# Gathering and adding an expert's 288 rows in pieces of 128, 128 and 32 instead of three of 96

## The chip, the cores and the metric

The kernel runs on one core of a Trainium2 chip. The metric is device time in microseconds (us) of one execution. Five engines work beside each other, each through its own instruction list in order: TensorE (PE, matmuls; its weight loads are shown as PEld), VectorE (DVE), ScalarE (ACT), GpSimd (POOL) and SyncE (SP, here a queue that only issues DMAs). They wait for one another on semaphores.

## The reference

Sixteen images of 128 channels and 48 x 48 pixels go through two blocks. The first is a mixer: layer norm, four 32-channel state-space branches (a projection, a 3 x 3 depthwise convolution, a scan along the pixels, a gate), a squeeze-excite factor, a projection. The second, cut to what matters here, is a mixture of experts in which each expert chooses its tokens:

```python
B, S, D = (8, 2048, 128); E, DFF = (16, 128); CAPACITY = 2
k = Sx // num_experts * CAPACITY
logits = jnp.einsum('bsd,de->bse', x, gate_weight)
affinity = jax.nn.softmax(logits, axis=-1).transpose(0, 2, 1)
gating, index = jax.lax.top_k(affinity, k)
x_in = jnp.take_along_axis(x[:, None, :, :], index[..., None], axis=2)
h = jax.nn.gelu(jnp.einsum('bekd,edh->bekh', x_in, w1) + b1[None, :, None, :])
x_e = jnp.einsum('bekh,ehd->bekd', h, w2) + b2[None, :, None, :]
weighted = gating[..., None] * x_e
```

The weighted rows are then added to their tokens. Here an image has 2304 tokens and 16 experts, so each expert takes 288 tokens of every image: 16 x 16 x 288 = 73,728 rows are gathered and 73,728 are added. Each block adds its input to its result.

## The kernel before

The work is a pipeline over images. A `step(s)` does the mixer of image s, the search for the chosen tokens of image s-1 (every expert's 288th affinity, digit by digit, then the positions), the experts of image s-2, and the output of image s-3. Steps 4 to 13 are a loop that runs two steps a turn; the others are written out. One function, `step`, is the order of the work: every engine calls it with its own class of methods (`Gather` for POOL, `Sync` for SP, `Scalar`, `Vector`, `Tensor`), and does those that it has. So the order of the calls in `step` is the order of the instructions on every engine; it was laid out by hand or by a planner outside the file.

Around the change the path of one expert is this. POOL's `gather` (L910) reads the expert's rows (128 values and 16 affinities each) from `rows_dram` into one of four buffers `G`, in three indirect DMAs of 96 rows; the row numbers are a column of `IDX`. PE's `turn` (L1573) transposes the three pieces into PSUM bank 6; ACT's `turned` (L1051, L1052) copies them to `XG` and keeps the expert's own affinities in `GT`, which frees `G`. PE's `layer1` (L1580) is one matmul into bank 7, ACT's `before` adds the bias into `PH`, and `gelu` goes over four experts at a time. Four experts later PE's `layer2` (L1586, L1589) makes three 96-row pieces of the result in bank 6, DVE's `weigh` (L1382) multiplies them by `GT` into one of four buffers `Y`, and POOL's `scatter` (L924) adds them to `acc_dram` in three indirect DMAs of 96 rows, with the row numbers in `IDA`. A scatter first waits until all earlier ones have landed, because two experts may choose the same token:

```python
wait(pool, S["acc_added"], (img * E + e) * 48)
```

In `step` POOL's calls alternate: one gather, one scatter, sixteen of each per step.

The lists of row numbers come from SP's `store_slots`: it writes the table `IX` to DRAM (L852), waits for it, and reads it back (L860) into `LR` in six small DMAs, one 96-slot piece of eight experts each. PE transposes `LR` (L1567) and DVE's `columns` makes `IDX` and `IDA` (L1371 to L1374). Only then may the first gather of the next image start. SP's `stack` (L833) issues the twelve DMAs that lay out the convolution's input of a third of the image, and `store_acc` (L839) writes the tokens to `acc_dram`, once per image.

## Time and profile before

| | |
|---|---|
| median of 3 runs | 2826.2 us (2824.09 to 2828.84) |
| profiled execution, its own time | 2826.6 us |
| its span (first to last instruction) | 2823.7 us |
| busy PE / DVE / ACT / POOL | 71% / 66% / 49% / 69% |
| mean granted clock of PE | 0.831 of full |
| indirect DMAs on POOL | 768 gathers, 768 additions |

An instruction of POOL of the kind DMA_INDIRECT is busy while it makes the descriptors of its transfer; the transfer itself comes later and is not part of that time. "Issue" as a releaser means idle time in which the engine waited for nothing that the profile shows. In a timeline each row has the start, the duration, the engine, the line, and in brackets the idle time ahead of it with what ended it.

### The profile page before, as it was taken

To read this page: it belongs to the slowest core of one execution; us is meant where nothing else is said; L and a number is where in the kernel's file an instruction comes from. 1 tells how busy PE (TensorE), PEld (TensorE's weight loads), DVE (VectorE), ACT (ScalarE), POOL (GpSimd) and SP (SyncE) were. 2 spreads that over 40 slices of the span, in tenths; PEclk is the share of its full clock that TensorE was granted. 3 is DMA by queue.
4 is the path that set the end of the run, shared out by engine and by line. 5 is a ranking of instruction groups with operands and counts; after the bars stand their busy time and mean duration, and the time that the engine had idled before them with its cause. 6 is when DMAs were issued, how large, how long until landed. Compare 5 with 4: busy or idle time off the path is not lost.

```text
span 2823.7 us, 38455 instructions
## 1 busy us (share of the span) xinstructions
PE 2005.6 (71%) x11080; PEld 1149.2 (41%) x11080; DVE 1875.0 (66%) x4666; ACT 1371.5 (49%) x2324; POOL 1955.1 (69%) x1551
## 2 busy tenths in 40 slices
PE   3776777778787788777877877878868677744442
PEld 1232344444445354444444443434444444433221
DVE  1459696869687686859686877769686859562000
ACT  1434355645646464546555564646555645423110
POOL 0000267878787887888787878788788878777773
PEclk7888799989989798889888998989889988755555
DMA  3030415363635445363636354544536362434332
GB/s 108 23 87 0 122 25 126 54 152 54 143 65 112 96 85 102 71 138 62 146 54 153 55 123 85 104 84 85 123 66 142 54 153 39 99 41 83 41 63 47
DMA packets 284644, 244.67 MB, mean 87 GB/s; under 512 B 52368, under 2 KB 251264, under 8 KB 282112
## 3 DMA queue, kind: packets, MB, share of 16 engines
q0 software_dynamic: 110592, 80.31, 22.7%
q1 hardware_dynamic: 173824, 161.62, 19.4%
q8 instruction: 105, 1.72, 0.3%
q14 instruction: 123, 1.01, 0.1%
HBM read 83.71 MB, written 99.09 MB: 65 GB/s over the span
## 4 chain that ended last, share of the span: by engine, by line
POOL 31%; issue 23%; PE 17%; DMA 9%; DVE 8%; SPq 5%; ACT 5%; POOLq 0%; DVEq 0%; ACTq 0%
POOL acc_dram L924 22%; POOL G L910 10%; PE psum L1421 6%; DMA acc_dram<-Y,IDA 5%; SPq L833 4%; PE psum L1395 4%; DMA G<-rows_dram,IDX 3%; DVE hots L1290 2%; PE psum L1589 2%; PE psum L1580 1%; PE psum L1431 1%; PE psum L1573 1%; DVE XS L1200 1%; PE psum L1586 1%; ACT RS L946 1%
## 5 line engine op out<-in xcount | busy, mean ns | idle before, releaser
L924 POOL DMA_INDIRECT acc_dram<-Y,IDA x768 | 1159.9, 1510 | 285.4 <-issue 246.2
L910 POOL DMA_INDIRECT G<-rows_dram,IDX x768 | 789.7, 1028 | 558.4 <-issue 525.3
L1290 DVE TENSOR_SCALAR_CACHE_REDUCE hots<-A,cand 96x384 f32<-96x384 f32 x720 | 401.4, 605 | 16.4 <-ACT A L1035 10.1
L1382 DVE TENSOR_TENSOR Y<-psum,GT 96x384 f32<-96x384 f32 x256 | 140.9, 550 | 389.4 <-PE psum L1589 282.7
L1573 PE MATMUL psum<-m_all,G 96*128 96x96 f32 x768 | 132.7, 289 | 313.8 <-DMA G<-rows_dram,IDX 275.7
L1051 ACT ACTIVATE XG<-psum 128x288 f32<-128x288 f32 x256 | 103.9, 406 | 390.5 <-PE psum L1573 382.7
L1395 PE MATMUL psum<-U,m_all 128*128 128x384 f32 x576 | 250.3, 565 | 37.4 <-DVE DH L1146 15.5
L1056 ACT ACTIVATE PH<-psum,b1s 128x288 f32<-128x288 f32 x256 | 126.9, 496 | 278.8 <-PE psum L1580 278.6
L1589 PE MATMUL psum<-w2s,PH 128*96 128x128 f32 x1536 | 261.5, 317 | 0.0
L1589 PEld LDWEIGHTS psum<-w2s,PH 128*96 128x96 f32 x1536 | 246.7, 199 | 28.1 <-issue 22.2
L1573 PEld LDWEIGHTS psum<-m_all,G 96*128 96x128 f32 x768 | 84.4, 158 | 420.7 <-issue 344.0
L1395 PE MATMUL psum<-SQ,m_all 128*128 128x384 f32 x576 | 228.7, 522 | 22.5 <-ACT SQ L952 13.5
L1580 PE MATMUL psum<-XG,w1s 128*128 128x288 f32 x512 | 211.5, 500 | 29.7 <-ACT XG L1051 19.4
L1421 PE MATMUL psum<-stack,wconv 96*32 96x384 f32 x1536 | 199.3, 626 | 41.2 <-DMA stack<-XS 21.8
L946 ACT ACTIVATE RS<-psum,v_all 128x768 f32<-128x768 f32 x144 | 129.4, 898 | 85.7 <-PE psum L1395 85.4
L1395 PEld LDWEIGHTS psum<-U,m_all 128*128 128x128 f32 x576 | 116.8, 216 | 117.8 <-DVE DH L1146 24.5
L952 ACT ACTIVATE SQ<-psum 128x768 f32<-128x768 f32 x144 | 114.1, 802 | 88.9 <-PE psum L1395 87.5
L1586 PE MATMUL psum<-b2p,pick 80*96 80x384 bf16 x256 | 103.9, 406 | 64.1 <-DVE Y L1382 35.0
L1395 PEld LDWEIGHTS psum<-SQ,m_all 128*128 128x128 f32 x576 | 106.4, 199 | 90.7 <-ACT SQ L952 30.5
L1067 ACT ACTIVATE OT<-psum 128x384 f32<-128x384 f32 x96 | 46.8, 488 | 175.8 <-PE psum L1597 174.6
L1580 PEld LDWEIGHTS psum<-XG,w1s 128*128 128x128 f32 x512 | 95.8, 223 | 86.6 <-issue 36.2
L949 ACT ACTIVATE RS<-RS 128x768 f32<-128x768 f32 x144 | 121.4, 843 | 4.5
(173 smaller groups left out, 3991.7 us busy)
## 6 DMA issues: line engine op xcount, KB each, us to landing
stack<-XS SPq DMA_DIRECT2D x384, 100.0 KB
rows_dram<-XT SPq DMA_DIRECT2D x16, 1296.0 KB
X<-in_x SPq DMA_DIRECT2D x16, 1152.0 KB, 6.2
acc_dram<-XT SPq DMA_DIRECT2D x16, 1152.0 KB, 6.1
FT<-acc_dram SPq DMA_DIRECT2D x96, 192.0 KB
out<-OT SPq DMA_DIRECT2D x96, 192.0 KB
G<-rows_dram,IDX POOLq DMA_INDIRECT x768
acc_dram<-Y,IDA POOLq DMA_INDIRECT x768
```

The source lines that it names most:

```text
L910: nc.gpsimd.indirect_dma_start(G[e % NG][:, c, :], None, rows_dram[of], bass.IndirectOffsetOnAxis(IDX[of][:, col:col + 1], 0)).then_inc(ga ...
L924: nc.gpsimd.indirect_dma_start(acc_dram, bass.IndirectOffsetOnAxis(IDA[of][:, col:col + 1], 0), Y[e % NY][:, c, :], None, compute_op=ALU.a ...
L946: nc.scalar.activation(halves(RS[t % 2][:]), slot(psum, ps), ACT.Ln, bias=V[eps], scale=scale).then_inc(S[ln], 1)
L1056: nc.scalar.activation(PH[:, j % NH, :], bank7[:, 0:CAP], ACT.Identity, bias=b1s[:, j:j + 1]).then_inc(S["bank7_clear"], 1)
L1290: last = v.tensor_scalar((GT1, EQ1, P1)[i], A[:], cand[:, i + 1:i + 2].bitcast(F32), 0.0, ALU.is_ge, ALU.add, accum_out=cnt[:, i:i + 1])
L1382: v.tensor_tensor(Y[e % NY][:], bank6[0:CHUNK, 0:3 * C].rearrange("p (c n) -> p c n", c=3), GT[:, e % NH, :].unsqueeze(2).to_broadcast([CH ...
L1395: last = mm(psum[:, 2 * ps + a, 0:CH], weights, src[:, at + a * CH:at + (a + 1) * CH], start=True, stop=True)
L1421: last = mm(psum[32 * k:32 * k + 32, 2 * t + a, 0:CH], wconv[:, k, dx, :], in_order(k, img, a), start=(dx == 0), stop=(dx == 2))
L1573: last = nc.tensor.transpose(bank6[:, c * CHUNK:(c + 1) * CHUNK], G[j % NG][:, c, 0:C], M["IDENT"][0:CHUNK, 0:CHUNK])
L1580: mm(bank7[:, 0:CAP], w1s[:, j, :], XG[j % 2][:], start=True, stop=True).then_inc(S["bank7_pe"], 1)
L1586: mm(bank6[0:CHUNK, 0:3 * C], pick[:, e:e + 1].to_broadcast([80, CHUNK]), b2p[:].unsqueeze(1).to_broadcast([80, 3, C]), start=True, stop=F ...
L1589: last = mm(bank6[0:CHUNK, c * C:(c + 1) * C], PH[:, e % NH, c * CHUNK:(c + 1) * CHUNK], w2s[:, e, :], start=False, stop=(c == 2))
```

## The change

Each expert's 288 slots are split into 128, 128 and 32 instead of 96, 96 and 96. A gather is two indirect DMAs of 128 rows (L941 of the new file). The 32 remaining slots of four experts lie together in one list of 128 and are gathered by one DMA into a new buffer `GM` with every fourth expert (L946). That makes 36 gathers per image instead of 48. An addition stays three indirect DMAs, of 128, 128 and 32 rows (L960, L963). `GM` gets a transpose and a copy of its own (`turn_mixed`, `turned_mixed`), `layer1` gets a second matmul of 32 columns, `layer2` a second bias matmul, `weigh` and the copy to `GT` are two instructions each. `LR` is read back in ten DMAs instead of six. The order of the calls in `step` is new nearly everywhere; the alternation of gathers and scatters is kept. The core of the diff:

```diff
-CHUNK = CAP // 3
+FULL = 128
+SHORT = CAP - 2 * FULL
+MIXED, SHORTS = 2 * E, 2 * E + E // 4
+LISTS = SHORTS + E
...
+    def turn_mixed(n):
+        if stream:
+            k_mixed[n] = eng.bank6()
+            eng.turn_mixed(s, n, k_mixed[n])
+
+    def turned_mixed(n):
+        if stream:
+            eng.turned_mixed(s, n, k_mixed[n])
...
-    def gelu(n):
+    def gelu(n, after):
         if stream:
-            eng.gelu(s, n, k_first[4 * n + 3])
+            eng.gelu(s, n, k_first[after])
...
-    G = [sb(f"G{i}", [CHUNK, 3, RW]) for i in range(NG)]
-    GT = sb("GT", [CHUNK, NH, 3])
-    XG = [sb(f"XG{i}", [128, CAP]) for i in range(2)]
+    G = [sb(f"G{i}", [FULL, 2, RW]) for i in range(NG)]
+    GM = [sb(f"GM{i}", [4 * SHORT, RW]) for i in range(2)]
+    GT = sb("GT", [FULL, NH, 3])
+    XG = [sb(f"XG{i}", [128, 2 * FULL]) for i in range(2)]
+    XM = [sb(f"XM{i}", [128, 4 * SHORT]) for i in range(2)]
     PH = sb("PH", [128, NH, CAP])
-    Y = [sb(f"Y{i}", [CHUNK, 3, C]) for i in range(NY)]
+    Y = [sb(f"Y{i}", [FULL, 3, C]) for i in range(NY)]
...
+    q.store_rows(s, par)
...
+    q.store_slots(s, kg)
...
+    f.stack(nxt, other, 1)
...
-                    for c in range(3):
-                        row, col = grp * 24 + c * EG, grp * EG * RD + c * (RD // 3)
+                    for c in range(2):
+                        row, col = (grp * 2 + c) * EG, grp * EG * RD + c * 8
                         sp.dma_start(LR[row:row + EG, :].rearrange("e (q r) -> e q r", q=QD),
-                                     own[:, :, col:col + RD // 3]).then_inc(S["slots_loaded"], 16)
+                                     own[:, :, col:col + 8]).then_inc(S["slots_loaded"], 16)
+                    row, col = SHORTS + grp * EG, grp * EG * RD + 16
+                    sp.dma_start(LR[row:row + EG, 0:SHORT].rearrange("e (q r) -> e q r", q=QD),
+                                 own[:, :, col:col + 2]).then_inc(S["slots_loaded"], 16)
+                    for h in range(2):
+                        row = MIXED + grp * 2 + h
+                        sp.dma_start(LR[row:row + 1, :].rearrange("o (e q r) -> o e q r", e=4, q=QD),
+                                     own[4 * h:4 * h + 4, :, col:col + 2].unsqueeze(0)).then_inc(S["slots_loaded"], 16)
 
             def fetch(self, s, n, k):
...
-                for c in range(3):
-                    col = e // EG * 24 + c * EG + e % EG
+                for c in range(2):
+                    col = (e // EG * 2 + c) * EG + e % EG
                     nc.gpsimd.indirect_dma_start(G[e % NG][:, c, :], None, rows_dram[of],
                                                  bass.IndirectOffsetOnAxis(IDX[of][:, col:col + 1], 0)).then_inc(
                                                      gathered[e % NG], 16)
+                if e % 4 == 0:
+                    col = MIXED + e // 4
+                    nc.gpsimd.indirect_dma_start(GM[e // 4 % 2][:], None, rows_dram[of],
+                                                 bass.IndirectOffsetOnAxis(IDX[of][:, col:col + 1], 0)).then_inc(
+                                                     mixed[e // 4 % 2], 16)
 
             def scatter(self, s, par, j, k):
 
...
-                for c in range(3):
-                    col = e // EG * 24 + c * EG + e % EG
+                for c in range(2):
+                    col = (e // EG * 2 + c) * EG + e % EG
                     nc.gpsimd.indirect_dma_start(acc_dram, bass.IndirectOffsetOnAxis(IDA[of][:, col:col + 1], 0),
                                                  Y[e % NY][:, c, :], None, compute_op=ALU.add).then_inc(S["acc_added"], 16)
+                col = SHORTS + e
+                nc.gpsimd.indirect_dma_start(acc_dram, bass.IndirectOffsetOnAxis(IDA[of][0:SHORT, col:col + 1], 0),
+                                             Y[e % NY][0:SHORT, 2, :], None, compute_op=ALU.add).then_inc(S["acc_added"], 16)
 
         image_steps(Gather())
...
+            def turned_mixed(self, s, n, k):
+                act.wait_ge(S["bank6_pe"], k)
+                nc.scalar.activation(XM[n % 2][:], bank6[:, 0:4 * SHORT], ACT.Copy).then_inc(S["bank6_clear"], 1)
+
             def turned(self, s, j, k):
                 act.wait_ge(S["bank6_pe"], k)
-                nc.scalar.activation(XG[j % 2][:], bank6[:, 0:CAP], ACT.Copy).then_inc(S["bank6_clear"], 1)
-                nc.scalar.activation(GT[:, j % NH, :], G[j % NG][:, :, C + j], ACT.Copy).then_inc(S["kept"], 1)
+                nc.scalar.activation(XG[j % 2][:], bank6[:, 0:2 * FULL], ACT.Copy).then_inc(S["bank6_clear"], 1)
+                own = GM[j // 4 % 2][j % 4 * SHORT:(j % 4 + 1) * SHORT, C + j:C + j + 1]
+                nc.scalar.activation(GT[0:SHORT, j % NH, 2:3], own, ACT.Copy)
+                nc.scalar.activation(GT[:, j % NH, 0:2], G[j % NG][:, :, C + j], ACT.Copy).then_inc(S["kept"], 1)
...
-                v.tensor_scalar(IDX[1 - par][:], bank7[0:CHUNK, 0:48], float(L // 2), None, ALU.add)
-                v.tensor_scalar(IDA[1 - par][:], bank7[0:CHUNK, 0:48], base[:], None, ALU.add).then_inc(S["bank7_clear"], 1)
+                v.tensor_scalar(IDX[1 - par][:], bank7[:, 0:SHORTS], float(L // 2), None, ALU.add)
+                v.tensor_scalar(IDA[1 - par][:], bank7[:, 0:LISTS], base[:], None, ALU.add).then_inc(S["bank7_clear"], 1)
...
-                v.tensor_tensor(Y[e % NY][:], bank6[0:CHUNK, 0:3 * C].rearrange("p (c n) -> p c n", c=3),
-                                GT[:, e % NH, :].unsqueeze(2).to_broadcast([CHUNK, 3, C]),
-                                ALU.mult).then_inc(S["bank6_clear"], 1)
+                v.tensor_tensor(Y[e % NY][:, 0:2, :], bank6[:, 0:2 * C].rearrange("p (c n) -> p c n", c=2),
+                                GT[:, e % NH, 0:2].unsqueeze(2).to_broadcast([FULL, 2, C]), ALU.mult)
+                v.tensor_tensor(Y[e % NY][0:SHORT, 2, :], bank6[0:SHORT, 2 * C:3 * C],
+                                GT[0:SHORT, e % NH, 2:3].to_broadcast([SHORT, C]), ALU.mult).then_inc(S["bank6_clear"], 1)
...
-                    if t < 2:
-                        wait(pe, S["xt"], s * TH + (t + 2 - TH))
+                    wait(pe, S["xt"], s * TH + (-1, 0, -2)[t])
...
+            def turn_mixed(self, s, n, k):
+                wait(pe, S["bank6_clear"], k - 1)
+                wait(pe, mixed[n % 2], (s - 2) * 32 + (n // 2 + 1) * 16)
+                nc.tensor.transpose(bank6[:, 0:4 * SHORT], GM[n % 2][:, 0:C], M["IDENT"]).then_inc(S["bank6_pe"], 1)
 
             def turn(self, s, j, k):
                 wait(pe, S["bank6_clear"], k - 1)
-                wait(pe, gathered[j % NG], (s - 2) * (E // NG * 48) + (j // NG + 1) * 48)
-                for c in range(3):
-                    last = nc.tensor.transpose(bank6[:, c * CHUNK:(c + 1) * CHUNK], G[j % NG][:, c, 0:C],
-                                               M["IDENT"][0:CHUNK, 0:CHUNK])
+                wait(pe, gathered[j % NG], (s - 2) * (E // NG * 32) + (j // NG + 1) * 32)
+                for c in range(2):
+                    last = nc.tensor.transpose(bank6[:, c * FULL:(c + 1) * FULL], G[j % NG][:, c, 0:C], M["IDENT"])
                 last.then_inc(S["bank6_pe"], 1)
 
             def layer1(self, s, j, k, turned):
                 wait(pe, S["bank7_clear"], k - 1)
                 pe.wait_ge(S["bank6_clear"], turned)
-                mm(bank7[:, 0:CAP], w1s[:, j, :], XG[j % 2][:], start=True, stop=True).then_inc(S["bank7_pe"], 1)
+                mm(bank7[:, 0:2 * FULL], w1s[:, j, :], XG[j % 2][:], start=True, stop=True)
+                mm(bank7[:, 2 * FULL:CAP], w1s[:, j, :], XM[j // 4 % 2][:, j % 4 * SHORT:(j % 4 + 1) * SHORT],
+                   start=True, stop=True).then_inc(S["bank7_pe"], 1)
 
             def layer2(self, s, j, k):
                 e = (j - 4) % E
                 wait(pe, S["bank6_clear"], k - 1)
                 wait(pe, S["gelu"], (s - 2) * 4 + j // 4)
-                mm(bank6[0:CHUNK, 0:3 * C], pick[:, e:e + 1].to_broadcast([80, CHUNK]),
-                   b2p[:].unsqueeze(1).to_broadcast([80, 3, C]), start=True, stop=False)
-                for c in range(3):
-                    last = mm(bank6[0:CHUNK, c * C:(c + 1) * C], PH[:, e % NH, c * CHUNK:(c + 1) * CHUNK], w2s[:, e, :],
-                              start=False, stop=(c == 2))
-                last.then_inc(S["bank6_pe"], 1)
+                mm(bank6[:, 0:2 * C], pick[:, e:e + 1].to_broadcast([80, FULL]),
+                   b2p[:].unsqueeze(1).to_broadcast([80, 2, C]), start=True, stop=False)
+                for c in range(2):
+                    mm(bank6[:, c * C:(c + 1) * C], PH[:, e % NH, c * FULL:(c + 1) * FULL], w2s[:, e, :],
+                       start=False, stop=(c == 1))
+                mm(bank6[0:SHORT, 2 * C:3 * C], pick[:, e:e + 1].to_broadcast([80, SHORT]), b2p[:], start=True, stop=False)
+                mm(bank6[0:SHORT, 2 * C:3 * C], PH[:, e % NH, 2 * FULL:CAP], w2s[:, e, :],
+                   start=False, stop=True).then_inc(S["bank6_pe"], 1)
```

On POOL, where the experts of one image end and those of the next begin (G and GM are the gather buffers, Y the buffers of weighted rows, IDX and IDA the lists of row numbers; x3 means three in a row), before:

```order
L910 DMA G0<-rows_dram1,IDX1 96x144 x3
L924 DMA acc_dram<-Y2,IDA0 36864x128 x3
L910 DMA G1<-rows_dram1,IDX1 96x144 x3
L924 DMA acc_dram<-Y3,IDA0 36864x128 x3
L910 DMA G2<-rows_dram1,IDX1 96x144 x3
```

and after, in the same place:

```order
L941 DMA G0<-rows_dram1,IDX1 128x144 x2
L946 DMA GM0<-rows_dram1,IDX1 128x144
L960 DMA acc_dram<-Y2,IDA0 36864x128 x2
L963 DMA acc_dram<-Y2,IDA0 36864x128
L941 DMA G1<-rows_dram1,IDX1 128x144 x2
L960 DMA acc_dram<-Y3,IDA0 36864x128 x2
L963 DMA acc_dram<-Y3,IDA0 36864x128
L941 DMA G2<-rows_dram1,IDX1 128x144 x2
```

Between two experts' additions there are now two gathers, and three only with every fourth expert.

On SP, at the end of a step (stack0, stack1, DH and DU hold the three thirds of the convolution's input, OT is the output, FT the fetched result), before:

```order
L833 DMA stack0<-XS0 32x800 x12
L875 DMA out<-OT1 128x384
L870 DMA FT1<-acc_dram 128x3x128
L846 DMA rows_dram0<-XT 128x18x144
L833 DMA stack1<-XS0 32x800 x12
L852 DMA slots_dram<-IX 128x288
L860 DMA LR<-slots_dram 8x16x6 x6
L839 DMA acc_dram<-XT 128x18x128
L833 DMA DH<-XS0 32x800 x2
```

and after:

```order
L906 DMA out<-OT1 128x384
L901 DMA FT1<-acc_dram 128x3x128
L870 DMA rows_dram0<-XT 128x18x144
L876 DMA slots_dram<-IX 128x288
L884 DMA LR<-slots_dram 8x16x8 x2
L887 DMA LR<-slots_dram 8x16x2
L891 DMA LR<-slots_dram 1x64x2 x2
L884 DMA LR<-slots_dram 8x16x8 x2
L887 DMA LR<-slots_dram 8x16x2
L891 DMA LR<-slots_dram 1x64x2 x2
L857 DMA stack1<-XS0 32x800 x12
L863 DMA acc_dram<-XT 128x18x128
```

The store and the reading of the slot table now stand ahead of the twelve DMAs of stack1; those of DH and DU have moved up to the place behind stack0.

On PE, at the beginning of a step, where expert 0 is turned and goes through its first layer and an older expert through its second (XG and XM are the turned rows, PH the hidden rows, stack0, stack1, DH and DU inputs of the convolution), before:

```order
L1573 MATMUL psum<-m_all,G0 128x96 x3
L1449 MATMUL psum<-se1,m_all 128x1
L1421 MATMUL psum<-stack0,wconv 32x384 x4
L1538 MATMUL psum<-cnt,sums 96x11
L1421 MATMUL psum<-stack1,wconv 32x384 x4
L1580 MATMUL psum<-XG0,w1s 128x288
L1586 MATMUL psum<-b2p,pick 96x384
L1589 MATMUL psum<-w2s,PH 96x128 x3
```

and after:

```order
L1623 MATMUL psum<-m_all,G0 128x128 x2
L1466 MATMUL psum<-DH,wconv 32x384 x2
L1466 MATMUL psum<-DU,wconv 32x384 x2
L1494 MATMUL psum<-se1,m_all 128x1
L1466 MATMUL psum<-stack1,wconv 32x384 x4
L1583 MATMUL psum<-cnt,sums 96x11
L1637 MATMUL psum<-b2p,pick 128x256
L1640 MATMUL psum<-w2s,PH 128x128 x2
L1642 MATMUL psum<-b2p,pick 32x128
L1643 MATMUL psum<-w2s,PH 32x128
L1629 MATMUL psum<-XG0,w1s 128x256
L1630 MATMUL psum<-XM0,w1s 128x32
```

An expert has nine matmuls here instead of eight, and the transpose of `GM`, once for four experts, comes some instructions earlier.

## Rows read from the trace of the kernel before

**Rows 1.** The page: busy time, share of the span and instructions of each engine.
```profile
PE 2005.6 (71%) x11080; PEld 1149.2 (41%) x11080; DVE 1875.0 (66%) x4666; ACT 1371.5 (49%) x2324; POOL 1955.1 (69%) x1551
```
**Rows 2.** Groups by form, POOL: busy us, mean ns | idle us before, with releasers.
```profile
L924 POOL DMA_INDIRECT acc_dram<-Y,IDA x768 | 1159.9, 1510 | 285.4 <-issue 246.2 <-DMA acc_dram<-Y,IDA 27.7 <-DVE Y L1382 7.9
L910 POOL DMA_INDIRECT G<-rows_dram,IDX x768 | 789.7, 1028 | 558.4 <-issue 525.3 <-ACT GT L1052 19.3 <-DMA acc_dram<-Y,IDA 9.7
```
**Rows 3.** Waits of POOL: total us, times, longest us.
```profile
POOL G L910 <- issue: 525.3, 722, 305.6
```
**Rows 4.** By tile, POOL: duration ns min/median/max, first and last start us.
```profile
L910 POOL DMA_INDIRECT G<-rows_dram,IDX x768: 914/956/3014, 311.8 to 2748.8; - x192
L924 POOL DMA_INDIRECT acc_dram<-Y,IDA x768: 1403/1441/3873, 367.4 to 2798.1; - x192
```
**Rows 5.** Timeline of POOL in the middle of the run, one scatter and its neighbours.
```profile
1572.59 0.92 POOL L910 DMA_INDIRECT G<-rows_dram,IDX  x1 [0.30 <-issue]
1573.81 1.47 POOL L924 DMA_INDIRECT acc_dram<-Y,IDA  x1 [0.30 <-issue]
...
1577.33 1.41 POOL L924 DMA_INDIRECT acc_dram<-Y,IDA  x1 [0.30 <-issue]
1579.05 0.96 POOL L910 DMA_INDIRECT G<-rows_dram,IDX  x1 [0.31 <-issue]
```
**Rows 6.** By line, SP: the DMA that ends each image's step (three stretches).
```profile
L839 SPq DMA_DIRECT2D acc_dram<-XT x2: 412/416/420, 171.9 to 308.6; - x2
L839 SPq DMA_DIRECT2D acc_dram<-XT x2: 411/416/420, 308.6 to 455.3; - x2
L839 SPq DMA_DIRECT2D acc_dram<-XT x13: 405/417/418, 613.5 to 2457.9; - x13
```
**Rows 7.** Windows: length, busy us (x) of PE, PEld, DVE, ACT, POOL, clock, DMA, GB/s.
```profile
171.90:308.60 136.70, 92.11 (x473) 43.74 (x465) 107.91 (x271) 58.76 (x83) 0.00 (x0) 0.81 0.21 56
308.60:455.30 146.70, 111.86 (x633) 59.69 (x634) 114.08 (x286) 78.71 (x133) 87.03 (x73) 0.88 0.36 78
1534.80:1690.40 155.60, 117.97 (x687) 68.07 (x687) 114.95 (x283) 84.25 (x143) 123.28 (x96) 0.89 0.47 97
2470.00:2750.00 280.00, 126.74 (x468) 86.89 (x468) 72.39 (x230) 66.92 (x144) 221.52 (x186) 0.52 0.36 57
```
**Rows 8.** Timeline of POOL at the end, where no gathers are left.
```profile
2757.57 1.42 POOL L924 DMA_INDIRECT acc_dram<-Y,IDA  x1 [2.62 <-DMA acc_dram<-Y,IDA]
...
2764.99 1.40 POOL L924 DMA_INDIRECT acc_dram<-Y,IDA  x1 [2.57 <-DVE Y L1382]
```
**Rows 9.** Groups by form, other engines: instructions that the change touches or resembles.
```profile
L1589 PE MATMUL psum<-w2s,PH 128*96 128x128 f32 x1536 | 261.5, 317 | 0.0
L1580 PE MATMUL psum<-XG,w1s 128*128 128x288 f32 x512 | 211.5, 500 | 29.7 <-ACT XG L1051 19.4 <-ACT PH L1056 5.4 <-DVE over L1301 3.5
L1382 DVE TENSOR_TENSOR Y<-psum,GT 96x384 f32<-96x384 f32 x256 | 140.9, 550 | 389.4 <-PE psum L1589 282.7 <-DMA acc_dram<-Y,IDA 105.2
L1573 PE MATMUL psum<-m_all,G 96*128 96x96 f32 x768 | 132.7, 289 | 313.8 <-DMA G<-rows_dram,IDX 275.7 <-DVE Y L1382 36.7 <-ACT OT L1067 0.7
L1586 PE MATMUL psum<-b2p,pick 80*96 80x384 bf16 x256 | 103.9, 406 | 64.1 <-DVE Y L1382 35.0 <-ACT XG L1051 23.0 <-ACT PH L1062 6.0
L1525 PE MATMUL psum<-gatec,X 128*128 128x16 f32 x576 | 90.2, 235 | 0.0
L1052 ACT ACTIVATE GT<-G 96x3 f32<-96x3 f32 x256 | 50.1, 196 | 0.0
```
**Rows 10.** Timeline, end of a step: SP's queue, DVE on the slot table, POOL's next image.
```profile
1517.91 11.55 SPq L833 DMA_DIRECT2D stack<-XS  x12
1529.81 0.37 SPq L852 DMA_DIRECT2D slots_dram<-IX  x1
1531.97 2.65 SPq L860 DMA_DIRECT2D LR<-slots_dram  x6
...
1522.69 0.46 DVE L1366 TENSOR_TENSOR IX<-psum,IX 128x288 f32<-128x288 f32 x1 [2.05 <-PE psum L1560]
...
1536.82 0.15 DVE L1374 TENSOR_SCALAR base<-base 96x1 f32<-96x1 f32 x1
...
1540.62 0.96 POOL L910 DMA_INDIRECT G<-rows_dram,IDX  x1 [0.30 <-issue]
```

555 lines of the change are left out of this document (281 added, 274 removed).

## The prediction

> **What bounds the kernel now.** I read the page first. No engine is busy more than 71% of the span, and POOL with 69% is not even the first [rows 1]: by shares nothing is the bound. So the next view is the groups of POOL, with what ended the idle time before each. Nearly all of that idle time is "issue", which means that POOL waited for nothing [rows 2], and 305.6 us of it is the one stretch before the first gather [rows 3]. The timeline shows what the rest is: 0.30 us between any two indirect DMAs, one like the other [rows 5]. Add it up. POOL's first gather starts at 311.8, its last addition at 2798.1 and ends 1.4 later [rows 4]: 2487.7 us. Busy in it are 1159.9 + 789.7 = 1949.6 [rows 2], and 1535 gaps of 0.30 are 460.5. Only 77.6 us are left in which POOL really waits. From its first gather on POOL is the bound, and the page's 69% hides it, since a gap of 0.30 us is not counted as busy and the first 312 us have no expert in them.
>
> An image costs POOL, by the medians [rows 4], 48 x (0.956 + 0.30) = 60.3 us of gathers and 48 x (1.441 + 0.30) = 83.6 us of additions, 143.9 in all. The images follow each other in (2457.9 - 613.5) / 12 = 153.7 us [rows 6]. The 9.8 between is mostly instructions that last longer than the median: the means are 0.072 and 0.069 above it [rows 2, 4], 48 x 0.141 = 6.8.
>
> **What the other engines could do without POOL.** Two stretches show it, early in the run. The image from 171.9 to 308.6 has no experts at all and takes 136.7. The next has gathers and first layers but POOL busy only 87 us of 146.7 [rows 6, 7]. So the other engines do not go much below 146.7 with experts, at least in the old order. In a full image they have holes: PE is busy 118.0 of 155.6, DVE 115.0 [rows 7].
>
> **The change: gathers.** Twelve instructions per image go (48 to 36), the rows stay 4608. What a gather costs by the instruction and what by the row, this trace can't say: all have 96 rows. The bounds are: all of it by the row, 0.956 / 96 = 10.0 ns, so 128 rows take 1.275 and the image saves 60.3 - 36 x 1.575 = 3.6; or none by the row, and the image saves 12 x 1.256 = 15.1. Nothing here excludes a price that grows faster than the rows; above 1.375 us per 128 rows the change would lose on POOL. My value comes from the nearest pair of rows. An addition of 96 rows differs from a gather of 96 rows in having each row also read the sum that it adds to, and takes 1.441 - 0.956 = 0.485 longer [rows 4], 5.05 ns per row. I take this as the price of a row in a gather too: 128 rows take 0.956 + 32 x 0.00505 = 1.118, the image 36 x 1.418 = 51.0. That is 9.2 us less per image.
>
> The Trainium skill, page "DMA: Bandwidth & Descriptors", section "Anatomy of one DMA — SWDGE (gpsimd) path", calls the generation of descriptors small and says that many can be emitted before their cost shows. By that rule the upper bound, 15.1, would hold; the 0.485 us by which equal row counts differ [rows 4] agrees with it only in part.
>
> **Additions.** They stay 48 per image with 4608 rows. With any price that is so much an instruction plus so much a row they cost the same: 32 x (1.441 + 0.162) + 16 x (1.441 - 0.323) = 69.2 = 48 x 1.441. I take 0. If a short one is no cheaper and a long one dearer, 32 x 0.162 = 5.2 per image is lost; if rows cost nothing it is 0 again.
>
> **A wait that gets nearer.** An addition waits until the one before has landed. Without a gather between them that takes 2.62 us from the end of the one to the start of the next [rows 8]. Before, three gathers fill 3 x 0.956 + 4 x 0.30 = 4.07; now two fill 2 x 1.118 + 3 x 0.30 = 3.14, for 12 of 16 experts. Landings between 3.14 and 4.07 were hidden and now show, at most 12 x 0.93 = 11.2 per image. Those over 4.07 were few (27.7 us in all, of which six of 2.6 stand at the end [rows 2, 8]), and the last piece is now a third as long, so I take less than 2.5 us, which the next point hides.
>
> **PE, ACT, DVE.** Per expert PE gets one more matmul in the first layer (two passes; the nearest are those of 16 columns, 0.235 each) and one more bias matmul (at most 0.406): up to 0.88, 14 us per image. The transposes are about even, 48 x 0.289 against 36 x 0.289 x 128/96. DVE's product becomes two, somewhere between 0.05 and 0.55 more, ACT gets one more copy of 0.196 [rows 9]; some 3 us per image each. PE's holes (37.6 us per image [rows 7]) hide this; if they don't, it is the third rival.
>
> **SP.** Ten DMAs instead of six read the slot table: 4 x 2.65 / 6 = 1.8 us more [rows 10]. But the table's store no longer stands behind twelve convolution DMAs. Before, the table was ready at 1522.69 + 0.46 and its store went out at 1529.81 [rows 10]: 6.7 us of queueing go, and the lists come about 4.9 earlier. That is needed: they were ready at 1536.97 and used at 1540.62. What is now queued behind them is stack1, needed a few convolutions into the next step. I take 0 in the run, and 1.8 once, ahead of the first gather.
>
> **The sum.** POOL alone allows 153.7 - 9.2 = 144.5 per image. The other engines allow about 146.7; I take 147.0. The 13 images from 455.3 to 2457.9 [rows 6] gain 6.7 each: 87 us. In the tail only the experts are left: 186 indirect DMAs in 280 us are 31 experts [rows 7], with 9.2 / 16 = 0.58 each: 18 us. Before the first gather +2. So -87 - 18 + 2 = -103, from 2826.6 us of the profiled execution (span 2823.7) to 2724. The median of the three runs, 2826.2, is the same within 0.4. Through the bounds of the gather's price the forecast's own range is 2690 to 2760.
>
> **Rivals.**
> First, rows are the price. POOL saves 3.6 per image, 13 x 3.6 + 31 x 0.23 - 2 = 52 us: 2775. For it: 1.441 to 0.956 is 3 to 2, and so are the ends of a row (two reads and a write against a read and a write). Against it: an instruction that reads its list must cost something by itself.
>
> Second, instructions are the price. POOL falls to 138.6 per image and the other engines set the pace, between 136.7 and 146.7; at 141.7 it is 13 x 12.0 + 31 x 0.94 - 2 = 183: 2644. For it: a gap and a start per instruction; against it the 0.485.
> The page named above would side with this one.
>
> Third, slower: PE's list becomes the bound. The stretch of 146.7 lacks four of sixteen second layers, 4 x (6 x 0.317 + 0.406) = 9.2, and the change adds up to 14. With all 23.2 on the path an image takes 169.9, with half of it 158.3: 13 x 4.6 - 18 + 2 = +44, 2870. It decides once more than 7.0 of the 23.2 is not hidden. For it: PE goes strictly in order, one PSUM bank is handed to and fro 42 times per image instead of 38. Against it: PE waits 275.7 us for gathers [rows 9] and idles 37.6 per image.
>
> Fourth, nothing gained: the landings fill what the gathers give back (9.2 of the at most 11.2), 2826.
>
> **Chances.** Forecast 0.52, rows 0.20, instructions 0.12, nothing 0.03, slower 0.13. A change under 0.2% (5.7 us) can't be told from none. So faster 0.84, same 0.03, slower 0.13. The range 2640 to 2800 holds the first three and leaves out about 0.17.
>
> **What would show it.** In the profile after: 576 gathers of 1.1 us (1.28 would be the first rival, 0.96 the second), additions with two medians near 1.60 and 1.12; 0.30 us gaps still between nearly all of them; `store_acc` 147 apart (154 or more: the third rival, with POOL's idle time ended by PE, ACT or DVE instead of "issue"); in the tail 0.58 us less per expert. If POOL's waits for landed additions pass 40 us in all, I misjudged the landing. A 128-row gather above 1.375 us would make the whole prediction wrong.

## The result, and the profile after

| | before | after |
|---|---|---|
| median | 2825.1 us (10 runs, 2822.1 to 2828.8) | 2797.8 us (8 runs, 2782.5 to 2816.2) |
| ratio after / before | | 0.9914, 95% interval 0.9882 to 0.9946 |
| profiled execution, own time / span | 2826.6 / 2823.7 us | 2786.4 / 2784.6 us |

The change makes the kernel 27 us faster; 101 were forecast. The profiled execution is one of the faster ones, so what follows accounts for its 39 us of span.

The page of the changed kernel, busy time of each engine, beside [rows 1]:

```profile
PE 2071.4 (74%) x11656; PEld 1220.6 (44%) x11656; DVE 1898.6 (68%) x4922; ACT 1442.0 (52%) x2644; POOL 1844.7 (66%) x1359
```

POOL has 192 instructions and 110 us less, all others have more. Its groups by form (busy us, mean ns | idle us before, with releasers) answer to [rows 2]:

```profile
L960 POOL DMA_INDIRECT acc_dram<-Y,IDA x512 | 858.7, 1677 | 276.6 <-issue 165.4 <-DVE Y L1429 73.3 <-DMA acc_dram<-Y,IDA 33.9
L941 POOL DMA_INDIRECT G<-rows_dram,IDX x512 | 549.7, 1074 | 544.5 <-DVE base L1419 321.3 <-issue 111.0 <-ACT GT L1097 72.2
L963 POOL DMA_INDIRECT acc_dram<-Y,IDA x256 | 364.3, 1423 | 78.0 <-issue 75.6 <-ACT XG L1094 2.1 <-DVE Y L1429 0.3
L946 POOL DMA_INDIRECT GM<-rows_dram,IDX x64 | 66.5, 1039 | 19.5 <-issue 19.5
```

Two waits have grown: 73.3 us for DVE's product `Y` (7.9 before), and 72.2 us that the view puts down to ACT's copy `GT` (19.3 before). That second name misleads. In the loop the wait stands ahead of the first gather of an image. One example, and two rows of POOL's waits in the window from 630 to 2440 us (total us, times, longest):

```profile
1697.01 1.03 POOL L941 DMA_INDIRECT G<-rows_dram,IDX  x1 [3.46 <-ACT GT L1097]
```
```profile
POOL G L941 <- ACT GT L1097: 42.7, 11, 6.2
POOL G L941 <- DVE base L1419: 9.3, 2, 6.4
```

By the code this gather waits for the new lists (`indexed`, which DVE's `columns` raises with its last operation, L1419), for the rows store, which in the example had landed at 1686.49, and for the buffer of expert 12 of the image before. The `GT` copy that ends 0.4 us ahead of it is that of expert 15, which it does not need; `columns` ended 1.0 us ahead of it, and nearly the same, 0.9 us, lies between the two where the view names DVE. So both rows, 52.0 us together, are a wait for the lists but for 0.6, and only some 30 of the 72.2 us, all but 0.6 of them in the first image, are a wait for a buffer. Before, no first gather in this window waited longer than the 0.3 us of any gap. By tile, with minimum, median and maximum in ns, beside [rows 4]:

```profile
L941 POOL DMA_INDIRECT G<-rows_dram,IDX x512: 946/1031/3212, 318.2 to 2713.1; - x171
L946 POOL DMA_INDIRECT GM<-rows_dram,IDX x64: 940/945/2054, 321.0 to 2689.0; - x64
L960 POOL DMA_INDIRECT acc_dram<-Y,IDA x512: 1553/1619/4197, 383.3 to 2760.7; - x171
L963 POOL DMA_INDIRECT acc_dram<-Y,IDA x256: 1331/1337/4207, 389.7 to 2762.5; - x128
```

Where the time went shows in the store that ends each step, the first three rows of [rows 6]. After, by line, for the first two stores and for the third to the last:

```profile
L863 SPq DMA_DIRECT2D acc_dram<-XT x2: 509/510/512, 180.9 to 323.8; - x2
...
L863 SPq DMA_DIRECT2D acc_dram<-XT x14: 410/450/623, 478.7 to 2443.6; - x14
```

So the sum of the prediction can be filled in with what was measured:

| part of the span | before | after | difference | forecast |
|---|---|---|---|---|
| up to the third store (head) | 455.3 | 478.7 | +23.4 | +2 |
| 13 images, third to last store | 2002.6 (154.0 each) | 1964.9 (151.1 each) | -37.7 | -87 |
| behind the last store (tail) | 365.8 | 341.0 | -24.8 | -18 |
| sum | | | -39.1 | -103 |

The loop gave 2.9 us an image, not 6.7, and the head took 23. Of the 37.7 us only 14 lie in the ten steps in the middle (153.7 each before, 152.3 after); the other 24 come from the first of the 13 and the last two. Did POOL's list not get shorter? It did. Windows of the middle of the run (length, busy us (x) of PE, PEld, DVE, ACT, POOL, clock, DMA share, GB/s), before and after:

```profile
630.00:2440.00 1810.00, 1412.57 (x8100) 811.55 (x8091) 1375.97 (x3411) 994.98 (x1693) 1449.12 (x1128) 0.88 0.47 96
```
```profile
630.00:2440.00 1810.00, 1472.62 (x8682) 877.68 (x8681) 1405.64 (x3635) 1058.72 (x1958) 1381.78 (x1003) 0.90 0.48 97
```

I call "POOL's need" of an image its busy time plus 0.30 us per instruction, the gap that stands between any two [rows 5]. Before: (1449.12 + 1128 x 0.30) / (1810 / 154.0) = 152.1 of a step of 154.0. After: (1381.78 + 1003 x 0.30) / (1810 / 151.1) = 140.5 of 151.1. POOL needs 11.6 less, 2.4 more than forecast, and now waits 10.6 us an image, 4.3 of them (52.0 in twelve images) for the lists. It is not the only bound any more.

The end of a step shows one thing that is late. The table `IX` is ready at 1676.41 + 0.46. Timeline of SP's queue, PE and DVE after, beside [rows 10]:

```profile
1676.41 0.46 DVE L1411 TENSOR_TENSOR IX<-psum,IX 128x288 f32<-128x288 f32 x1 [2.51 <-PE psum L1605]
...
1678.47 0.39 SPq L870 DMA_DIRECT2D rows_dram<-XT  x1
1679.21 3.77 SPq L876 DMA_DIRECT2D slots_dram<-IX  x1
1687.20 0.81 SPq L884 DMA_DIRECT2D LR<-slots_dram  x2
...
1691.77 1.51 SPq L891 DMA_DIRECT2D LR<-slots_dram  x2
1693.33 3.76 SPq L857 DMA_DIRECT2D stack<-XS  x6
...
1694.84 0.48 PE L1612 MATMUL psum<-m_all,LR 128*128 128x128 f32 x1 [6.75 <-DMA LR<-slots_dram]
1695.45 0.20 DVE L1416 TENSOR_SCALAR IDX<-psum 128x36 uint32<-128x36 f32 x1 [5.59 <-PE psum L1612]
```

The slots store stands directly behind the 1296 KB store of the rows; the reads, which wait for it to land, start 8.0 us after its issue (1679.21 to 1687.20), against 2.2 before [rows 10]. From `IX` to `IDX` it is 1695.45 - 1676.87 = 18.6 us; before, the same two events are 1523.15 and 1536.41, 13.3. In this image the lists do not come 4.9 us earlier, as I wrote, but 5.3 later, and PE, DVE and POOL stand still for them. It is no typical image of the kernel before: over the twelve images whose first gather lies in the window, `IX` to `IDX` took 9.4 to 13.3 us before (11.3 on the mean) and 17.7 to 22.4 after (19.3). On the mean the lists are 8.0 us later.

### The profile page after: what moved, and what is told of

It reads as the page before. It is cut to its first block, busy times and chain, and to the rows that moved or that the text cites. A ratio compares the mean times of both kernels' runs of the same rounds, so it can differ in the third digit from the quotient of the medians.

```text
span 2784.6 us, 40284 instructions
## 1 busy us (share of the span) xinstructions
PE 2071.4 (74%) x11656; PEld 1220.6 (44%) x11656; DVE 1898.6 (68%) x4922; ACT 1442.0 (52%) x2644; POOL 1844.7 (66%) x1359
## 3 DMA queue, kind: packets, MB, share of 16 engines
q0 software_dynamic: 104448, 80.30, 22.4%
## 4 chain that ended last, share of the span: by engine, by line
PE 20%; issue 17%; POOL 16%; DMA 13%; DVE 12%; ACT 7%; SPq 4%; POOLq 0%; DVEq 0%; ACTq 0%
POOL acc_dram L960 9%; DMA acc_dram<-Y,IDA 8%; PE psum L1441 6%; POOL G L941 5%; PE psum L1466 3%; SPq L857 3%; DMA G<-rows_dram,IDX 2%; DVE XS L1245 2%; DVE hots L1335 2%; POOL acc_dram L963 2%; DMA slots_dram<-IX 2%; ACT hots L1085 1%; DVE XS L1247 1%; PE psum L1629 1%; PE psum L1569 1%
## 5 line engine op out<-in xcount | busy, mean ns | idle before, releaser
L960 POOL DMA_INDIRECT acc_dram<-Y,IDA x512 | 858.7, 1677 | 276.6 <-issue 165.4
L941 POOL DMA_INDIRECT G<-rows_dram,IDX x512 | 549.7, 1074 | 544.5 <-DVE base L1419 321.3
L963 POOL DMA_INDIRECT acc_dram<-Y,IDA x256 | 364.3, 1423 | 78.0 <-issue 75.6
L1094 ACT ACTIVATE XG<-psum 128x256 f32<-128x256 f32 x256 | 97.3, 380 | 404.4 <-PE psum L1623 403.2
L1427 DVE TENSOR_TENSOR Y<-psum,GT 128x256 f32<-128x256 f32 x256 | 107.2, 419 | 255.4 <-PE psum L1643 201.2
L1441 PE MATMUL psum<-SQ,m_all 128*128 128x384 f32 x576 | 245.0, 552 | 36.1 <-ACT RS L985 14.5
L1623 PE MATMUL psum<-m_all,G 128*128 128x128 f32 x512 | 123.3, 328 | 149.3 <-DMA G<-rows_dram,IDX 130.6
L1629 PE MATMUL psum<-XG,w1s 128*128 128x256 f32 x512 | 197.3, 472 | 48.9 <-DVE over L1346 22.1
L1640 PE MATMUL psum<-w2s,PH 128*128 128x128 f32 x1024 | 180.7, 306 | 0.0
L1640 PEld LDWEIGHTS psum<-w2s,PH 128*128 128x128 f32 x1024 | 159.1, 221 | 8.6 <-issue 8.1
L1623 PEld LDWEIGHTS psum<-m_all,G 128*128 128x128 f32 x512 | 63.2, 164 | 217.7 <-issue 186.2
L991 ACT ACTIVATE SQ<-psum 128x768 f32<-128x768 f32 x144 | 114.5, 796 | 70.5 <-PE psum L1441 67.8
L1629 PEld LDWEIGHTS psum<-XG,w1s 128*128 128x128 f32 x512 | 95.4, 221 | 109.2 <-issue 33.9
L1466 PE MATMUL psum<-DH,wconv 96*32 96x384 f32 x384 | 97.0, 559 | 42.5 <-DMA DU<-XS 32.2
L1630 PEld LDWEIGHTS psum<-XM,w1s 128*128 128x128 f32 x512 | 115.9, 226 | 21.2
```

Of the source, the lines that this page charges most:

```text
L941: nc.gpsimd.indirect_dma_start(G[e % NG][:, c, :], None, rows_dram[of], bass.IndirectOffsetOnAxis(IDX[of][:, col:col + 1], 0)).then_inc(ga ...
L960: nc.gpsimd.indirect_dma_start(acc_dram, bass.IndirectOffsetOnAxis(IDA[of][:, col:col + 1], 0), Y[e % NY][:, c, :], None, compute_op=ALU.a ...
L963: nc.gpsimd.indirect_dma_start(acc_dram, bass.IndirectOffsetOnAxis(IDA[of][0:SHORT, col:col + 1], 0), Y[e % NY][0:SHORT, 2, :], None, comp ...
L1441: last = mm(psum[:, 2 * ps + a, 0:CH], weights, src[:, at + a * CH:at + (a + 1) * CH], start=True, stop=True)
L1466: last = mm(psum[32 * k:32 * k + 32, 2 * t + a, 0:CH], wconv[:, k, dx, :], in_order(k, img, a), start=(dx == 0), stop=(dx == 2))
L1623: last = nc.tensor.transpose(bank6[:, c * FULL:(c + 1) * FULL], G[j % NG][:, c, 0:C], M["IDENT"])
```

## The experiments

All ratios are against the kernel before, run on the same chip beside it. "Step" is the mean of 13 intervals as in the table above, "need" POOL's need; these two and the third store are those of one profiled execution, whose own time stands beside them. Where that lies off the median, so does the step: 13 us of time are 1 us of step if they all lie in the loop. (The expectations take the mean of ten intervals in the middle, by which before is 153.7 and after 152.3, and put the changed kernel's need at 138.6; by the rows above it is 140.5.)

| run | median us | ratio, 95% interval | profiled us | third store | step | need |
|---|---|---|---|---|---|---|
| changed kernel | 2797.8 | 0.9914 (0.9882-0.9946) | 2786.4 | 478.7 | 151.1 | 140.5 |
| before_less_4 | 2759.7 | 0.9753 (0.9731-0.9776) | 2761.0 | 456.2 | 150.1 | 144.8 |
| before_less_2 | 2717.5 | 0.9610 (0.9589-0.9631) | 2707.7 | 455.5 | 147.7 | 138.5 |
| before_no_third | 2667.0 | 0.9427 (0.9412-0.9441) | 2648.5 | 455.2 | 145.7 | 126.2 |
| after_less_2 | 2697.6 | 0.9542 (0.9513-0.9571) | 2699.2 | 477.0 | 146.7 | 127.4 |
| no_short_add | 2664.4 | 0.9420 (0.9386-0.9454) | 2669.2 | 474.4 | 146.3 | 114.5 |
| pieces_alone | 2817.3 | 0.9962 (0.9950-0.9974) | 2799.6 | 465.4 | 153.0 | 142.3 |
| slots_ahead | 2771.4 | 0.9811 (0.9769-0.9854) | 2764.9 | 476.4 | 149.5 | 141.1 |
| ahead_and_head | 2772.6 | 0.9791 (0.9764-0.9817) | 2773.5 | 477.6 | 150.4 | 140.9 |
| ahead_eight | 2770.9 | 0.9788 (0.9755-0.9821) | 2784.0 | 475.8 | 151.2 | 141.6 |
| ahead_less_2 | 2671.3 | 0.9445 (0.9413-0.9476) | 2675.0 | 476.1 | 145.1 | 127.6 |
| slots_split | 2827.0 | 0.9999 (0.9985-1.0012) | 2828.7 | 469.0 | 155.1 | 140.9 |
| slots_behind_stack | 2846.0 | 1.0064 (1.0038-1.0090) | 2851.0 | 467.5 | 156.9 | 141.6 |
| lists_first | 2812.1 | 0.9943 (0.9926-0.9959) | 2825.9 | 483.1 | 154.0 | 141.4 |
| six_reads | 2796.9 | 0.9903 (0.9880-0.9926) | 2795.8 | 473.3 | 152.3 | 141.2 |
| fewer_short | 2805.8 | 0.9936 (0.9916-0.9957) | 2806.1 | 480.2 | 152.5 | 141.5 |
| fewer_all | 2790.9 | 0.9857 (0.9820-0.9895) | 2795.1 | 473.3 | 152.3 | 141.4 |
| fewer_all_ahead | 2780.6 | 0.9846 (0.9816-0.9877) | 2764.0 | 476.5 | 149.3 | 141.2 |

### What do the new gathers and additions cost POOL?

The gathers stand in the profile after. For the additions one run cuts the second addition of an expert to 16, 64, 96 or 112 rows (its other rows are left out of the result). The edit in short:

```diff
-                for c in range(2):
+                (second addition, by e % 4:)
+                IDA[of][0:16 | 0:64 | 0:96 | 0:112, col:col + 1], Y[e % NY][0:16 | 0:64 | 0:96 | 0:112, 1, :]
```

> The changed kernel with the second addition of an expert cut to 16, 64, 96 or 112 rows in turn (the other rows of it are not added): what an addition costs by its rows. By the prediction's price, 0.96 us an instruction and 5.05 ns a row: 1.04, 1.28, 1.44, 1.52. If the instruction is nearly all below 96 rows, as 1.337 for 32 rows suggests: 1.31, 1.39, 1.44, 1.53.

Tiles of this run, in the order of 16, 32, 64, 96, 112 and 128 rows (minimum/median/maximum ns):

```profile
L962 POOL DMA_INDIRECT acc_dram<-Y,IDA x64: 1302/1324/2164, 387.2 to 2723.1; - x64
...
L970 POOL DMA_INDIRECT acc_dram<-Y,IDA x256: 1315/1337/4298, 388.8 to 2746.4; - x128
...
L964 POOL DMA_INDIRECT acc_dram<-Y,IDA x64: 1422/1422/2678, 397.0 to 2730.1; - x64
...
L966 POOL DMA_INDIRECT acc_dram<-Y,IDA x64: 1442/1456/2679, 406.3 to 2737.4; - x64
...
L968 POOL DMA_INDIRECT acc_dram<-Y,IDA x64: 1476/1476/4057, 416.3 to 2744.7; - x64
...
L959 POOL DMA_INDIRECT acc_dram<-Y,IDA x256: 1562/1627/4197, 382.7 to 2742.8; - x128
```

From 16 to 112 rows an addition grows by 0.152 us, 1.6 ns a row. The 128 rows take 0.151 more, but not all of that is the price of the last 16: in this run they are the first addition of an expert, and the place counts. In the kernel before, the medians of an expert's first, second and third addition of 96 rows each are 1.464, 1.438 and 1.412 us; in the changed kernel the first of 128 rows takes 1.625 and the second 1.581. In the second place, then, the last 16 rows add 0.105. The instruction is nearly the whole price. So a third of the rows costs 1.337 of 1.441 us, and the full pieces cost 1.619: 32 x 1.619 + 16 x 1.337 - 48 x 1.441 = +4.0 us an image. The gathers give 48 x 1.256 - 32 x 1.331 - 4 x 1.245 = 12.7. The two together, -8.7, are near the -9.2 of the forecast, out of two terms that were each off by 4. By the means of the groups instead of the medians it is +3.9 and -14.4, -10.5 together, which is nearer to the 11.6 by which the need fell.

### What follows when only POOL's list is shorter?

In the next three runs the additions of third pieces are left out (their part of the result with them), of one expert in four or in two or of all: POOL's list alone changes. (The counts that others wait for are lowered to match, here and below.)

```diff
-                for c in range(3):
+                for c in range(3 if e % 4 else 2):     # before_less_4; e % 2 in before_less_2; range(2) in before_no_third
```

> The kernel before without the third addition of one expert in four, so part of the result is left out. Pieces and order are the old ones; only POOL's list is shorter: 4 x (1.44 + 0.30) = 7.0 us an image, from the 152.5 that POOL needs (its busy time and its gaps of 0.3) to 145.5, near the 144.5 that my prediction reckoned for the change. Theory M (the step takes the larger of what POOL needs and what the others allow, 147.4 by the run without any third addition; this is how the prediction's sum was made): 13 x 6.3 = 82 us in the loop and 31 x 0.43 = 13 us behind it, about 2730. Theory S (the two lists wait for one another at a few places in each step, so that with needs this near a step takes 3 to 4 us more than the larger): a step of 150 to 152, 13 x 2 to 4 = 26 to 50 us and 13 us, 2760 to 2790.

> The kernel before without the third addition of one expert in two, so part of the result is left out: 13.9 us of POOL's list an image less, which leaves 138.6, as much as the changed kernel has, with the old pieces and order on all other engines. Theory M: 147.4 a step, 82 us in the loop and 31 x 0.87 = 27 us behind it, about 2715. Theory S: 149 to 150 a step, 50 to 60 us and 27, 2740 to 2750. If it is a little above 2715, what the changed kernel has more (2798) is the price of its new pieces and order on the other engines and on SP, not of the shorter list of POOL.

> The kernel before without its third addition of each expert (a third of the rows is not added): 1.741 us per expert less on POOL, 27.9 per image, all else as it was. It shows what the other engines allow in the old order. If 146.7, as predicted: 13 x 6.7 + 31 x 1.7 = 140 us less, about 2685. If 150 or more: at most 13 x 3.7 + 53 = 101 less, 2725 or more. If POOL were still the bound: 16 x 25 less, about 2430.

The store that ends a step, third to last, in before_less_4, before_less_2 and before_no_third:

```profile
L839 SPq DMA_DIRECT2D acc_dram<-XT x14: 405/417/418, 456.2 to 2407.2; - x14
```
```profile
L839 SPq DMA_DIRECT2D acc_dram<-XT x14: 405/417/417, 455.5 to 2375.3; - x14
```
```profile
L839 SPq DMA_DIRECT2D acc_dram<-XT x14: 405/417/418, 455.2 to 2349.0; - x14
```

The step of before_no_third, 145.7, I call the floor: what the other engines allow. It comes from an execution 18.5 us under that run's median, so at the median it can be up to 1.4 us higher, and the expectations took 147.4. Theory M, the larger of two needs, which is how my sum was made, fails near the crossing: with a need of 144.8 and a floor of 145.7 the step is 150.1, and before_less_4 comes out at 2760, at the near end of S (2760 to 2790), where M had 2730. Further off it holds: before_less_2 is at 2717 (M: 2715, S: 2740 to 2750). That two in-order lists with nearly equal needs wait for one another at a few places in each step, and neither can make that up, is my reading of this; no run here takes such a wait away by itself.

These runs also tell what the old pieces and order do with the need of the changed kernel. Between 138.5 (2717.5) and 144.8 (2759.7), 140.5 gives, by a straight line, 2731 us and a step of 148.4. My forecast, 2724, is about that. The changed kernel has 67 us more by the medians; by the profiled executions it is some 62, of which 2.7 x 13 = 35 lie in the loop, 23 in the head and some 4 in the tail. This is what the new pieces and order cost beside POOL's list, which I had put at nothing.

The same from the changed kernel's side, without the 32-row additions of every second expert, or of all:

```diff
+                if e % 2 == 0:          # after_less_2; no_short_add: always
+                    return
                 col = SHORTS + e
```

> The changed kernel without the 32-row addition of one expert in two, so part of the result is left out: 8 x 1.63 = 13 us of POOL's list an image less, from 138.6 to 125.6; without all of them it was 148.7 a step and 2664. Theory M: 148.7 a step already, 13 x 3.6 = 47 us and 31 x 0.82 = 25 us less than the changed kernel, about 2725. Theory S: about 150.5 a step, 13 x 1.8 = 23 and 25, about 2750.

> The changed kernel without its 256 additions of 32 rows (their part of the result is left out), all else the same. This takes 1.34 + 0.30 us per expert off POOL, 26 us per image. Theory P: POOL is the bound, so the images come at least 15 us closer, 2540 to 2600 us. Theory Q: the images stay about 148 to 151 us apart, as other engines set the pace; only the tail of two images (30 experts, up to 1.6 us each) and the waits for landings gain: 2710 to 2750 us.

13 us of POOL an image bring 100 us, more than either theory had; before_less_2 brought 108 to the kernel before with 13.6. The next 13 bring 33 us and only 0.4 a step; most of the rest lies in the tail (22 us of the profiled spans). So POOL still sets much of the step. The floor of the other engines is not seen to have risen: 146.3 in the new order, from an execution 5 us over its median, against 145.7 in the old one, from one 18.5 under it.

### The late lists

```diff
# slots_ahead: store first, reads where store_slots stood
+    q.store_slots(s, kg)
     q.store_rows(s, par)
...
-    q.store_slots(s, kg)
+    q.load_slots(s)
# slots_behind_stack: f.stack(nxt, other, 1) ahead of q.store_slots(s, kg)
# slots_split: store in its place, f.stack(nxt, other, 1), then q.load_slots(s)
```

> Part of the new order undone: the twelve DMAs of stack1 are issued ahead of the slot table's store again. Theory Q (SP's queue is what holds the changed kernel at 151.2 us per image): SP now stands 8 us behind the table's store, because the 1.3 MB store of the rows was issued just ahead of it (store issued at 1679.21, landed about 1687.1), then 6.1 us in ten reads, and only then issues stack1. Undone, the store should land in 2 to 3 us and stack1 about 14 us earlier, while the lists come about as late as now; PE's wait for stack data (39.3 us of PE, 42.8 of its loads) should go, its wait for the lists (64.0 us in all) stay or grow by up to 2.7 us per image. So the time between the kernel before and the changed one, or 5 to 20 us under the changed one: 2778 to 2793 us. Theory P (POOL is still the bound, dearer 128-row additions ate the gain): no difference from the changed kernel, 2798.

> The table's store stays where the change put it, but SP issues stack1 before it waits for the store and reads the lists. Theory Q: stack1 comes 14 us earlier and the lists at about the same time as in the changed kernel, so PE's waits for stack data go and those for the lists (64.0 us) stay: 10 to 30 us under the changed kernel, about 2775 us. Theory P: 2798, as the changed kernel.

> The table's store is issued ahead of the rows' store instead of behind it; the reads of the lists and stack1 follow in the changed kernel's order. Theory Q: the store lands in 2 to 3 us instead of 7.9, the lists come about 5 us earlier, stack1 about 5 us earlier, PE waits 20 to 30 us for the lists in all instead of 64.0, and the time falls by 30 to 60 us, to 2740 to 2770 us. Theory P: 2798.

SP's queue at the end of a step in slots_ahead:

```profile
1658.86 0.34 SPq L877 DMA_DIRECT2D slots_dram<-IX  x1
1659.45 0.38 SPq L871 DMA_DIRECT2D rows_dram<-XT  x1
1663.19 1.52 SPq L887 DMA_DIRECT2D LR<-slots_dram  x2
```

The reads start 4.3 us after the store's issue instead of 8.0. That alone takes 26 us off the changed kernel, and the intervals of the two ratios lie apart. Making the lists later costs 29 and 48 us, where I had expected a gain from the earlier `stack`: that theory was wrong, it is the lists that are waited for. PE waits 37.1 us for `LR` in the changed kernel, 11.1 before, 93.2 in slots_behind_stack. (The expectations add the wait of the weight loads, much of which is the same time over again, and so have 64.0 and 21.8.) In slots_ahead PE still waits 37.1. What goes is POOL's wait for the lists ahead of the first gather of an image, 52.0 us in the window from 630 to 2440, of which this row is left:

```profile
POOL G L944 <- ACT GT L1100: 7.0, 4, 3.2
```

The mean from `IX` to `IDX` falls from 19.3 to 15.6 us with it. ahead_less_2 asks whether this hangs on POOL's list:

```diff
# slots_ahead with the lines of after_less_2
+                if e % 2 == 0:
+                    return
```

> The same with the slots store issued ahead of the rows store. If the late lists are a part of what the other engines allow (theory Q), the gain of issuing the store first stays or grows when POOL is relieved: 25 us or more below the run without it, 2695 to 2725. If the gain came from POOL's side (gathers and additions that start sooner after the lists are there), it goes when POOL has slack: within 10 us of the run without it.

The gain stays, 26 us, with 13 us an image taken off POOL. So it does not hang on how full POOL's list is; POOL's wait ahead of the first gathers of twelve images falls here too, from 49 to 14 us. The late lists cost the step time that a shorter list of POOL does not give back.

Is it the ten reads? six_reads drops the four that fill the mixed lists, ahead_eight makes them two, and lists_first puts store and reads ahead of the rows store:

```diff
# six_reads
-                    for h in range(2):
-                        row = MIXED + grp * 2 + h
...
# ahead_eight: slots_ahead with
+                    sp.dma_start(LR[row:row + 2, :].rearrange("o (e q r) -> o e q r", e=4, q=QD),
# lists_first
+    q.store_slots(s, kg)
+    q.load_slots(s)
     q.store_rows(s, par)
```

> The changed kernel without the four reads a step that fill the mixed lists, each of one partition; the mixed lists stay zero, so the mixed rows gathered are the wrong ones and part of the result is left out. It takes four issues of some 0.67 us, 2.7 us, from between the slots store and the turning of the lists, and as much from before the third stack. Theory Q (each us by which the lists come later costs the step some 0.3 to 0.4 us, as issuing them 4 us sooner gave back 26 us of 2797 and a later list cost 48): 2.7 x 0.35 x 16 = 15 us less than the changed kernel, about 2780. Theory O (the floor rose because of the extra small instructions on TensorE, ScalarE and VectorE): no change, 2790 to 2800.

> The slots store issued ahead of the rows store (2771 when tried), and the four one-partition reads of the mixed lists made two reads of two partitions each. The result is the reference's. Theory Q: two issues of 0.67 us fewer a step, 1.3 x 0.35 x 16 = 7 us: 2755 to 2770. Theory O: as with ten reads, 2768 to 2775.

> The changed kernel with the slots store and the ten reads of the lists both ahead of the rows store, which now comes some 10 us later; then the third stack. The result is the reference's. Theory Q: the lists land without the 1.3 MB store beside them, 2 to 4 us sooner than with the slots store alone put ahead (2771), so 2750 to 2771. The other way: the rows store becomes the late one, the copies of the next tokens (which wait for it) and the third stack behind it cost more than the lists give: 2785 to 2830.

No gain shows: 2797 with six reads, 2771 with eight. But the two runs don't decide it. The 7 us expected of ahead_eight are less than its interval (9 us to either side). And six_reads is no clean test: the lists do come 3.4 us sooner on the mean (15.9 us after `IX`, not 19.3), and POOL's wait for them falls from 52.0 to 14.5 us, but its mixed lists all name the same row, and PE now waits longer for the mixed gathers, in the window from 630 to 2440 first of the changed kernel and then of six_reads:

```profile
PE psum L1617 <- DMA GM<-rows_dram,IDX: 10.1, 10, 2.4
```
```profile
PE psum L1613 <- DMA GM<-rows_dram,IDX: 28.4, 20, 3.6
```

So my price of 0.35 us per us of lateness is neither confirmed nor refuted, and what the extra reads cost stays open; shown is the effect of the wait for the slots store. lists_first, 2812, does not show what earlier lists are worth either: its reads begin as soon as in slots_ahead (4.9 us after `IX` on the mean), but PE comes to the lists later (in the window it waits 76.2 us there for ACT), `IDX` is written 21.0 us after `IX`, and POOL's wait for the lists grows to 75 us. With the rows store behind everything, what waits for it costs more than the earlier reads give. slots_ahead has the better place, and with it a kernel that leaves nothing out and beats both: 0.981 of before. The two other versions with the store ahead agree (0.9791 and 0.9788).

### The pieces without the order, and the head

```diff
# pieces_alone: the old step, with ahead of each turn(4 * n)
+    turn_mixed(n)
+    turned_mixed(n)
```

> The new pieces (128, 128, 32, the mixed gather, ten reads of the lists) in the old order of the calls; each turn and copy of GM stands directly ahead of the turn of its first expert. Theory Q (what holds the images apart is how late the lists of row numbers come): the ten reads bring them 3.5 us later than before, which uses up the 3.6 us by which they were early, PE waits longer for the lists than before (21.8 us in all), and the images stay 151 to 154 us apart: 2790 to 2830 us. Theory O (the old order would have allowed 147, and the rest of the new order is what lost it): 146 to 148 us per image, 2720 to 2750.

In the old order the pieces give 11 us, with a step of 153.0 at a need of 142.3 (in an execution 18 us under the median, so the usual step is longer). By the ratios (0.9962 and 0.9914) the new order is worth another 14 us, though it lengthens the head: third store at 465.4 here, 455.3 before, 478.7 after. Of the 23 us, the pieces make 10 and the order 13, 8 of these in the first step, in which no expert runs (first store 172.5 here, 180.9 after). The first convolutions in PE's timeline after:

```profile
73.63 0.85 PE L1466 MATMUL psum<-DH,wconv 96*32 96x384 f32 x2 [32.25 <-DMA DU<-XS]
```

The new order begins a step with a convolution on the third whose twelve DMAs (into `DH` and `DU`) are the last issued at the start. One run issues them second:

```diff
-    for t in range(TH):
+    for t in (0, 2, 1):
         eng.stack(b, par, t)
```

> The slot table's store ahead of the rows' store, as in slots_ahead (2771), and in the first image the convolution's thirds are loaded in the order 0, 2, 1 instead of 0, 1, 2, since the new order begins with third 2. If the 9 us by which the first image's step became longer (171.9 before, 180.9 after) are the wait for the third twelve DMAs, 5 to 9 us go: 2762 to 2766. If they come from the rest of the new order: 2771.

PE then starts at 65.8, but the third store is no sooner (477.6 against 476.4 in slots_ahead). The wait was not what the head's 8 us hang on; what they hang on is open.

### Is it PE's list, or the small work on all engines?

```diff
# fewer_short: for three experts in four neither short matmul of layer 1 nor of layer 2
+                if j % 4:
+                    mm(bank7[:, 0:2 * FULL], w1s[:, j, :], XG[j % 2][:], start=True, stop=True).then_inc(S["bank7_pe"], 1)
+                    return
# fewer_all: also no short copy to GT on ACT, no short product on DVE, for three in four
```

> The changed kernel with the short matmuls of both layers (32 rows) issued for one expert in four only: 24 of 32 of the layer-1 short matmul, of the short bias matmul and of the short layer-2 matmul are left out in each image, so part of the result is left out. By the changed kernel's rows they are 12.3 us of TensorE's busy time an image (88.9, 111.7 and 62.1 us in all, three quarters, over 16). Theory O (TensorE's list carries the step, as my third rival had it): 5 to 12 us an image less, 2600 to 2720. Theory Q (the late lists and POOL's waits carry it, TensorE has slack): under 1.5 us an image, 2775 to 2800.

> The changed kernel with the small work of the short pieces left out for three experts in four on all three engines: TensorE's short matmuls (as in the run before), VectorE's short scaling (12 x 0.269 = 3.2 us an image) and ScalarE's short copy of the gates (12 x 0.197 = 2.4 us), so part of the result is left out. The lists, the gathers, the additions, the order and POOL's list stay. Theory W (the small work on the three engines together is what lifts the floor from the old pieces' 149.1 at this POOL need): the loop falls by 3 us a step, 40 to 60 us, 2740 to 2760. Theory R (it is not the engines' work but when the lists, gathers and scaled rows come in the step): under 1 us a step, 2780 to 2805.

> The same with the slots store issued ahead of the rows store. Theory W: 2715 to 2735, what the old pieces give at this POOL need (2717). Theory R: as the changed kernel with the store ahead, 2755 to 2775; what is then left to 2717 lies in the order (15 us in the first four steps alone) and in the pieces' waits.

In the middle window of fewer_all PE is busy less, 1408.77 against 1472.62:

```profile
630.00:2440.00 1810.00, 1408.77 (x7844) 810.41 (x7837) 1367.38 (x3468) 1006.98 (x1798) 1382.49 (x993) 0.87 0.47 96
```

Yet its step is 152.3, and 2791 us against 2798 is within the intervals (by the ratios it may be up to 16 us), where theory W had 40 to 60; PE's work turns into waits for gathers (107.9 us in this window, 57.4 in the changed kernel). The granted clock is 0.87 here and 0.90 in the changed kernel, but the matmuls hardly last longer (547 against 552 ns for one 128x384 form, 562 against 554 for the convolution's), so a slower clock doesn't explain the missing gain. Theory W falls: fewer_all_ahead, at 2780.6, is far from its 2715 to 2735 too. Theory O falls with fewer_short, which at 2805.8 is slower than the changed kernel, if anything. R, that the price lies in when lists, gathers and products come in the step, is what is left over; its range holds fewer_all, but fewer_all_ahead lies 6 us above it, and fewer_short 6 above what Q had.

## Why the prediction was wrong, step by step

**Right in sign, and in that POOL's list was the bound before.** The kernel is faster and POOL's need fell by 11.6 us an image. Before, the need was 152.1 of a step of 154.0, and before_less_4, which takes 7 us an image off POOL's list alone, is 66 us faster. With the changed kernel's need, the old pieces and order would run 2731 by interpolation, near the forecast.

**Gathers: mis-sized.** 9.2 us an image was forecast, 12.7 is measured: 128 rows take 1.031 us (0.945 in the mixed gathers), not 1.118, and the upper bound, no price for rows (15.1), was nearer. The Trainium skill's page "DMA: Bandwidth & Descriptors" (section "Anatomy of one DMA — SWDGE (gpsimd) path") says that many descriptors can be emitted before their cost shows. The 1.6 ns a row that additions show from 16 to 112 rows agrees with it, the 0.105 us that the next 16 rows add does not.

**Additions: mis-sized.** 0 was taken, +4.0 is measured, near the bad end of its bounds (5.2). That POOL's total came out near the forecast was luck: the two errors cancel.

**A wait that gets nearer: right.** Landed additions are waited for 33.9 us in all, under the 40 named.

**PE, ACT, DVE: right that the amount is hidden, as far as the runs show.** Their busy time grew by 4.1, 4.4 and 1.5 us an image (up to 14, and some 3 each, were allowed for). Without most of the small work the kernel gains no more than its intervals. The third rival, PE's list, falls with it: fewer_short is not faster.

**SP: the failed step, with the wrong sign.** I saw the queue of DMAs that the table's store no longer stands behind, and not the 1296 KB rows store that it now does. The lists come 5.3 us later in the image that I read, 8.0 on the mean, instead of 4.9 earlier. Even the 6.7 us of queueing that were to go were those of the worst image: over twelve images the table's store went out 3.2 us after `IX` on the mean. POOL waits 52.0 us for the lists in the loop, where it did not wait before, and issuing the table's store ahead of the rows store gives back 26 us. I also looked for a cost only "once, ahead of the first gather": +2 was taken and +23 came, 10 of them with the pieces, 13 with the new order.

**The sum: "the other engines allow about 146.7; I take 147.0".** For the old order that was good (145.7 by the profiled execution of before_no_third), but it was used as a bound that a step reaches. before_less_4 shows a step 4.4 us above it where the two needs are alike, before_less_2 2.0 at a need of 138.5; the changed kernel stands at 151.1. The sign of this was to be `store_acc` 154 apart for the third rival; at 151 with POOL's waits on DVE's products and on the lists it lies between the forecast and that.

**What stays open.** Of the 67 us over the old pieces at the same need, 26 are the late lists and up to 23 the head (the lists' share in the head, which slots_ahead shortens by 2, is in both). Some 20 are left. They are neither PE's short matmuls nor, beyond the intervals, the small work on the three engines; the number of reads stays open. The trace shows one more place: in the window from 630 to 2440, twelve images, POOL waits 62.1 us for DVE's products in the changed kernel, 64.5 in slots_ahead and 2.7 before, and 43 of the 62 stand ahead of the addition of expert 5. What that wait costs was not tested: no run moves `weigh`. Larger rings of `G` and `Y`, which would let POOL run ahead, weren't tried either.

## What to carry to other kernels

When one engine's list becomes shorter, add its need and that of the others up separately, but don't expect the step to reach the larger one where they come close: here it stood 4.4 us above it with the two within 1% of each other, and 2.0 with 5% between them. Take the run with the list cut further as a measure. Read the name that a view gives to a wait against the code: where an instruction waits for several semaphores, the last to change need not be the one it waited for. Look for what a small DMA is queued behind on its queue, not only for how many are ahead of it: the table of 147 KB behind 1296 KB landed only when these had (the rows store, issued at 1678.47, landed at 1686.49; the reads behind the table began at 1687.20). And before laying out an order anew, follow one small result that opens the next stage (here the lists) from its last operand to its first use, in both orders.

## What the hardware showed

- By the medians an indirect addition, second of its expert, costs 1.32 us of POOL with 16 rows, 1.48 with 112 and 1.58 with 128. The place counts: an expert's first, second and third addition of 96 rows take 1.46, 1.44 and 1.41, its gathers of 96 rows 0.96, 0.96 and 0.92, and gathers of 128 rows 1.03, 0.98 and 0.945.
- A 147 KB store issued 0.74 us behind a 1296 KB one on the same queue was waited for 8.0 us, one issued ahead of it 4.3, one behind 100 KB transfers 2.2 (on the mean of twelve images 7.7, 3.4 and 2.3).
- The changed kernel spreads over 1.2% between executions, the kernel before over 0.25%. Why is open: before_less_4, where POOL's need and the floor are closest, spreads over 0.2% only.
